# A new order of all stages in a transformer block on eight cores, with eight of the hyperbolic passes on the vector engine instead of five

## The chip, the cores and the metric

The kernel runs on the eight cores of one Trainium2 chip. Each core works on one of eight sequences of 1024 tokens with 128 channels, and no core waits for another. The time is that of the slowest core, in device microseconds. A core has five engines, each with an instruction list of its own that it works through strictly in order: TensorE (PE; its weight loads are PEld), the vector engine (DVE), ScalarE (ACT), GpSimd (POOL) and the queue that issues the DMAs (SP). They wait for each other through semaphores.

## What is computed

```python
x = x + layernorm(attn(layernorm(x)))
x = x + layernorm(ffn(layernorm(x)))

# attn: q, k, v of 16 heads of 8 channels, rotary embedding on q and k, causal
heads 0..5    softmax(q k / sqrt(8)) v
heads 6..9    inner = q k - tq tk,  tq = sqrt(1/curv + |q|^2), tk alike
              arg   = max(-curv * inner, 1 + 1e-7)
              dis   = sqrt(1/curv) * arccosh(arg)
              softmax(1 / (1e-6 + dis)) v            # the hyperbolic heads
heads 10..15  softmax(sqrt(8) * qn kn) v,  qn = q/|q|, kn = k/|k|
y = concat(heads) @ proj_w.T + proj_b
# ffn: relu(x @ W1q.T + b1) @ W2q.T + b2, W1q and W2q rounded to -1, 0, 1
```

## The kernel before

The 16 heads are worked in four groups of four: groups 0, 1 and 2 hold the ordinary heads, group 3 the hyperbolic ones. Queries stand in two chunks of 512, keys in blocks of 128. A chunk and a key block up to the diagonal make a step: 4 steps for the first chunk (widths 512, 384, 256 and 128) and 8 for the second (512 five times, then 384, 256, 128), 12 in all (`STEPS`, `span`).

For an ordinary group and a step, `fill` lets TensorE write the scores to a bank of PSUM (`psS`, L631, L634), ScalarE takes their exponential into `Pt` (L798), and `pv` adds the weighted sum in `psO` (L643). The softmax subtracts the row maximum, which has to be known first: the `max` stages compute the scores once more the other way round (PE L690, L693) and the vector engine reduces them (L1047). `m_split` (L1094 to L1103) splits the maxima of a chunk into three bf16 parts, `mts` transposes them (PE L618, DVE L1108), and four DMAs (L598) write them as extra rows of `QA`, so that the next fills subtract them. No fill of a group and chunk starts before its rows have landed.

For the hyperbolic group each of the 12 steps is a *pass* that goes round the engines on one of four tiles `Rt`:

- `hs`: scores (PE L663) to `Ut` (DVE L967); `hv`: u(u+2) into `Rt` (DVE L974, called V in the text)
- `h_ln`, `h_root`: the square root as Ln and Exp (ACT L803, L807), then the **root addition** `add_root` (L460)
- `h_cosh`: Ln (ACT L811), then the **distance** `distance` (L464, four instructions)
- `h_lnd`, `h_inv`: the inverse as Ln and Exp (ACT L815, L819), then the **shift** by the row maximum `mB` (L471), and on a diagonal step a mask on GpSimd (L1286)
- `h_exp`: the exponential (ACT L826), `h_pv`: the weighted sum (PE L643)

Root addition, distance and shift can each run on GpSimd or on the vector engine; the table `CHOICE` says which, for each pass. `mB` is the row maximum of four heads spread over all partitions (PE L708, DVE L1087), one copy for each head; a shift waits for all four.

The end, `yT`, `proj`, `c_mid`, `c_norm`, `cT`, `f1`, `f2` and `c_out`, takes the tokens in four pieces (4, 2, 1 and 1 blocks of 128): projection (PE L724), layer norms, and the two products of the feed-forward part (PE L737, L746).

What sets the order: `ORDER`, a list of 454 stages by name. `in_order` turns it into `STAGES`, where a name stands for the next unit of its kind. Every engine walks through the same list and issues its own share of each stage. So the place of a word sets, for each engine that has a share in it, what stands ahead of it. Two PSUM banks (`psM`) are used in turn by all stages in `IN_BANKS`, in the order of the list; TensorE cannot go on to a unit until the one two before it has been read out.

Of the kernel before, what the change touches and what calls it, by code (L numbers as in the profile page):

```python
# [168 lines left out]


ORDER = """
a_stats*2 a_norm*2 fills xT qkv*4 n_power xT square n_root qkv*2 n_scale qkv*2 split*2 part*2 w_abs n_term square
n_term hterm w_tern n_power n_root load n_scale w_tot split*2 part hterm part hs*5 fill*2 hv hs max_h*5 hs h_ln max1*3
max_h*4 max1 hs h_root hs h_cosh hv max_h h_ln max_h hs hv h_root fill*2 max1 pv h_ln fill hm_u max1 hm_root hm_dist
hs hm_split h_root h_ln load hv m_split1 pv*2 h_cosh load h_lnd load h_cosh fill max_h mts1 max_h*2 hs*3 fill h_root
fill mth max0*2 h_lnd*2 h_cosh mb*2 h_inv hs fill*2 pv mb*2 h_inv*2 oev max0*2 h_lnd fill*2 pv max_h h_inv max_h pv
max_h*2 ot max_h h_exp fill hs max_h fill max0 pv*2 hs*2 max_h*2 h_exp fill hs fill oev h_pv hv pv fill*2 h_pv h_ln hv
fill max_h h_root fill pv*2 ot max1 max0*3 h_ln max0 h_root max0*2 fill max0 fill max_h*2 pv h_exp max_h hs*3 max_h
h_exp max_h*2 fill*2 hs m_split0 h_cosh*2 max1 h_pv*2 mts0 hv pv*2 hs fill*2 max_h hs h_ln max_h*2 pv*2 hs*2 h_root
max_h*2 h_lnd max_h fill*2 oev max_h*2 h_lnd max_h max0 fill*2 max1*3 hm_root pv hm_u h_cosh max1 hm_dist h_ln hv  # L180
hm_split h_root fill h_lnd max1 fill h_inv max1*3 pv mth hs*2 max1*4 m_split1 mb*2 h_cosh mts1 mb*2 pv h_inv hs h_lnd
h_inv oev_h ot fill*2 pv oev max0*2 fill max0*2 fill max0 pv max0*2 pv h_exp*2 ot_h max0 hs fill h_pv fill*3 hv hs*3
h_inv h_exp max0 h_ln h_exp max0 h_root max0 h_pv max0*7 fill hs max0 ot h_ln fill hv pv*2 max0*4 fill max0*2 h_root
yT m_split0 pv fill*2 mts0 proj h_cosh pv*2 h_cosh h_pv fill*2 pv fill*2 h_lnd oev c_mid pv fill*2 hs*2 h_inv hs fill
c_norm h_lnd fill hv pv cT fill h_pv ot f1 h_inv h_ln*2 hv f1*2 h_exp f1 h_root*2 pv*2 fill*2 h_cosh f2 h_exp fill*2
h_cosh h_pv pv h_pv pv h_lnd h_inv oev_h oev fill*2 h_lnd ot ot_h yT pv*2 oev h_inv h_exp*2 proj h_pv oev_h ot ot_h yT
oev c_mid h_pv oev_h ot ot_h c_norm proj yT cT proj c_mid*2 f1 c_norm*2 f1 f2 cT*2 c_out*2 f1*2 f2*2 c_out*2
"""
# [1150 lines left out]
```

## Time and profile before

| what | before |
| --- | --- |
| median of 3 runs | 259.84 us (259.01 to 261.25) |
| the profiled run | 259.53 us |
| span of its slowest core (core 0) | 257.7 us |
| spans of the eight cores | 252.3 to 257.7 us |
| DVE busy on core 0 | 190.5 us (74%) |
| PE busy | 184.4 us (72%) |
| ACT busy | 181.0 us (70%) |
| POOL busy | 153.3 us (59%) |

Busy time is that of instructions that compute; an engine that waits, or whose sequencer works, is idle. In the chain of work that ended last PE has 39%, DVE 29%, ACT 8%, DMA 8%, POOL 5% of the span: no engine holds it alone.

### The profile page before, as it was taken

To read this page: it belongs to the slowest core of one execution; us is meant where nothing else is said; L and a number is where in the kernel's file an instruction comes from. 1 tells how busy PE (TensorE), PEld (TensorE's weight loads), DVE (VectorE), ACT (ScalarE), POOL (GpSimd) and SP (SyncE) were. 2 spreads that over 40 slices of the span, in tenths; PEclk is the share of its full clock that TensorE was granted. 3 is DMA by queue.
4 is the path that set the end of the run, shared out by engine and by line. 5 is a ranking of instruction groups with operands and counts; after the bars stand their busy time and mean duration, and the time that the engine had idled before them with its cause. 6 is when DMAs were issued, how large, how long until landed. Compare 5 with 4: busy or idle time off the path is not lost.

```text
span 257.7 us, 3629 instructions; the slowest of 8 cores (252.3 to 257.7 us)
## 1 busy us (share of the span) xinstructions
PE 184.4 (72%) x1114; PEld 79.7 (31%) x1114; DVE 190.5 (74%) x431; ACT 181.0 (70%) x190; POOL 153.3 (59%) x137
## 2 busy tenths in 40 slices
...
DMA packets 6356, 9.39 MB, mean 36 GB/s; under 512 B 886, under 2 KB 5342, under 8 KB 5762
## 3 DMA queue, kind: packets, MB, share of 16 engines
...
q8 instruction: 10, 0.16, 0.3%
...
## 4 chain that ended last, share of the span: by engine, by line
PE 39%; DVE 29%; ACT 8%; DMA 8%; issue 6%; POOL 5%; SPq 4%; POOLq 0%; DVEq 0%; ACTq 0%
PE psO L643 10%; DVE mx L1047 9%; PE psS L631 7%; PE psM L690 6%; DMA KA<-k_parts 4%; PE psM L618 3%; PE psM L746 3%; ACT Pt L798 3%; DVE Rt L974 3%; PE psM L737 3%; DVE Ut L967 2%; DMA x<-x 2%; DVE early L967 2%; PE psM L671 2%; PE psM L663 2%
## 5 line engine op out<-in xcount | busy, mean ns | idle before, releaser
L798 ACT ACTIVATE Pt<-psS 128x1024 f32<-128x1024 f32 (+2 forms) x60 | 53.9, 938 | 29.0 <-PE psS L634 19.7
L1047 DVE TENSOR_REDUCE mx<-psM 128x1 f32<-128x512 f32 (+3 forms) x96 | 59.2, 652 | 10.1 <-PE psM L690 5.8
L690 PE MATMUL psM<-KA,QA 128*128 128x512 bf16 (+3 forms) x120 | 40.5, 371 | 13.4 <-DVE mx L1047 7.5
L471 POOL TENSOR_TENSOR Rt<-Rt,mB 128x2048 f32<-128x2048 f32 (+3 forms) x11 | 39.0, 3546 | 18.3 <-ACT Rt L819 9.5
L631 PE MATMUL psS<-QA,KA 128*128 128x512 bf16 (+3 forms) x144 | 40.3, 367 | 1.6 <-ACT Pt L798 1.5
L460 POOL TENSOR_TENSOR Rt<-Rt,early 128x2048 f32<-128x2048 f32 (+1 forms) x5 | 20.6, 4129 | 27.4 <-ACT Rt L807 27.3
L464 POOL TENSOR_SCALAR Rt<-Rt,rcv 128x512 f32<-128x512 f32 (+3 forms) x40 | 27.4, 686 | 15.1 <-ACT Rt L811 12.4
L643 PE MATMUL psO<-Pt,V 128*32 128x512 f32 (+3 forms) x288 | 33.2, 560 | 0.9 <-ACT Pt L798 0.9
L663 PE MATMUL psM<-QA,KA 128*128 128x512 bf16 (+3 forms) x48 | 16.5, 399 | 13.4 <-issue 7.6
L690 PEld LDWEIGHTS psM<-KA,QA 128*128 128x128 bf16 x120 | 12.0, 103 | 43.3 <-DVE mx L1047 28.1
L631 PEld LDWEIGHTS psS<-QA,KA 128*128 128x128 bf16 x144 | 14.3, 107 | 21.7 <-issue 12.1
L811 ACT ACTIVATE Rt<-Rt 128x2048 f32<-128x2048 f32 (+3 forms) x12 | 17.6, 1483 | 4.6 <-POOL Rt L460 4.6
L634 PE MATMUL psS<-kb,identb 128*128 128x128 bf16 x96 | 20.3, 243 | 0.0
L803 ACT ACTIVATE Rt<-Rt 128x2048 f32<-128x2048 f32 (+3 forms) x12 | 17.7, 1488 | 3.5 <-DVE Rt L974 3.5
L826 ACT ACTIVATE Rt<-Rt 128x2048 f32<-128x2048 f32 (+3 forms) x12 | 17.7, 1490 | 2.8 <-POOL Rt L1286 1.6
L967 DVE TENSOR_SCALAR early<-psM 128x512 f32<-128x512 f32 x20 | 13.1, 684 | 7.7 <-PE psM L663 7.1
L693 PE MATMUL psM<-kb,identb 128*128 128x128 bf16 x80 | 18.4, 253 | 0.0
L815 ACT ACTIVATE Rt<-Rt 128x2048 f32<-128x2048 f32 (+3 forms) x12 | 17.7, 1482 | 0.2 <-DVE Rt L464 0.2
L819 ACT ACTIVATE Rt<-Rt 128x2048 f32<-128x2048 f32 (+3 forms) x12 | 17.7, 1487 | 0.0
L807 ACT ACTIVATE Rt<-Rt 128x2048 f32<-128x2048 f32 (+3 forms) x12 | 17.7, 1484 | 0.1
L460 POOL TENSOR_TENSOR Rt<-Rt,Ut 128x512 f32<-128x512 f32 (+2 forms) x5 | 15.8, 3159 | 2.4 <-ACT Rt L807 2.2
L1223 POOL TENSOR_TENSOR vare_c<-mv_c,epsln 128x1 f32<-128x1 f32 (+2 forms) x12 | 2.5, 206 | 21.0 <-DVE mv_c L946 21.0
...
## 6 DMA issues: line engine op xcount, KB each, us to landing
...
```

The costliest lines, as they stand in the source:

```text
L460: engine.tensor_tensor(tile(k), tile(k), Ut[k % 2][:, :, 0:span(k)[1]], ALU.add).then_inc(pass_done_by, 1)
L464: last = engine.tensor_scalar(tile(k)[:, h, :], tile(k)[:, h, :], rcv[:, h:h + 1], EPS_HYP, ALU.mult, ALU.add)
L471: engine.tensor_tensor(tile(k), tile(k), mB[:, :, t0 - HALF * c:t0 - HALF * c + w], ALU.subtract).then_inc(sub_done[place("shift", k)], 1)
L631: last = nc.tensor.matmul(o, keys(slot, s), queries(slot, t0, w), start=True, stop=not diag, skip_group_check=True)
L634: last = nc.tensor.matmul(o[:, 0:P], identb, mask_kq, start=False, stop=True, skip_group_check=True)
L643: last = nc.tensor.matmul(psO[32 * h:32 * h + 32, int(g == HYP_GROUP), o:o + w], V[:, s, VW * (G * g + h):VW * (G * g + h) + 32], tile[:, ...
L663: last = nc.tensor.matmul(misc(u)[:, w * h:w * h + w], keys(slot, STEPS[k][1]), queries(slot, t0, w), start=True, stop=True, skip_group_ch ...
L690: last = nc.tensor.matmul(o, queries(s, P * tb, P), KA[:, kh, s, 0:kn], start=True, stop=not diag, skip_group_check=True)
L693: last = nc.tensor.matmul(o[:, kn - P:kn], identb, mask_qk, start=False, stop=True, skip_group_check=True)
L798: nc.scalar.activation(Pt[:, n % PR, hr[0]:hr[1], 0:w], scores_of(i, hr[1] - hr[0], w), ACT.Exp).then_inc(s_free[i % 2], 1)
L967: nc.vector.tensor_scalar(Ut[k % 2][:, h0:h0 + nh, 0:w], misc(u)[:, 0:nh * w].rearrange("p (h t) -> p h t", h=nh), -1.0, ARG_MIN, ALU.mult ...
L1047: nc.vector.tensor_reduce(mx[:, kh, i0:i0 + ns, tb], misc(u)[:, 0:ns * kn].rearrange("p (s k) -> p s k", s=ns), AX.X, ALU.max).then_inc(fr ...
```

## The change

`ORDER` is another list of the same 454 stages, from the first word to the last, and `CHOICE` puts other passes on the vector engine: eight instead of five (root additions 1 and 11, distances 2, 7, 9 and 10, shifts 5 and 9). Five entries differ. No instruction is added or taken away but for those that change their engine. The first and the last lines of the list, two from the middle, and the table:

```diff
 ORDER = """
-a_stats*2 a_norm*2 fills xT qkv*4 n_power xT square n_root qkv*2 n_scale qkv*2 split*2 part*2 w_abs n_term square
-n_term hterm w_tern n_power n_root load n_scale w_tot split*2 part hterm part hs*5 fill*2 hv hs max_h*5 hs h_ln max1*3
+xT a_stats*2 a_norm fills a_norm qkv*4 square xT n_power n_root qkv*2 n_scale n_term qkv*2 split*2 part*2 n_term w_abs
+n_power square hterm n_root load n_scale w_tot split*2 hterm part*2 w_tern hs*5 fill*2 hv max_h*6 h_ln hs*2 h_root
...
-h_inv h_exp max0 h_ln h_exp max0 h_root max0 h_pv max0*7 fill hs max0 ot h_ln fill hv pv*2 max0*4 fill max0*2 h_root
-yT m_split0 pv fill*2 mts0 proj h_cosh pv*2 h_cosh h_pv fill*2 pv fill*2 h_lnd oev c_mid pv fill*2 hs*2 h_inv hs fill
+h_exp*2 h_root max0*6 hv h_pv pv ot_h max0 fill*2 h_ln h_pv max0*2 fill max0*2 fill max0 m_split0 pv ot h_root fill
+mts0 yT h_cosh fill*2 pv*2 proj pv*2 h_cosh fill oev fill*2 hs*2 pv hs c_mid h_lnd fill*3 h_inv fill h_ln hv*2 c_norm
...
-oev c_mid h_pv oev_h ot ot_h c_norm proj yT cT proj c_mid*2 f1 c_norm*2 f1 f2 cT*2 c_out*2 f1*2 f2*2 c_out*2
+c_mid ot oev_h proj ot_h c_norm c_mid yT cT proj c_mid f1*2 c_norm*2 f2 cT*2 f1*2 c_out*2 f2*2 c_out*2
 """
@@
 CHOICE = {
-    "add_root": [0, 1, 0, 0, 0, 0, 0, 0, 0, 0, 1, 0],
-    "distance": [0, 0, 0, 0, 0, 0, 0, 1, 0, 1, 0, 0],
-    "shift": [0, 0, 0, 0, 0, 1, 0, 0, 0, 0, 0, 0],
+    "add_root": [0, 1, 0, 0, 0, 0, 0, 0, 0, 0, 0, 1],
+    "distance": [0, 0, 1, 0, 0, 0, 0, 1, 0, 1, 1, 0],
+    "shift": [0, 0, 0, 0, 0, 1, 0, 0, 0, 1, 0, 0],
 }
```

Three places in the instruction lists, each before and after the change.

First the vector engine at `m_split` of group 0's second chunk (L1094 to L1103). Before:

```order
L974 SCALAR_TENSOR_TENSOR Rt<-Ut 128x4x384
L1047 TENSOR_REDUCE mx<-psM 128x1 x6
L1165 COPY xT<-psM 128x512
L1094 TENSOR_TENSOR mm<-mx 128x4x4
L1096 TENSOR_SCALAR msp<-mm 128x4x4
L1098 SCALAR_TENSOR_TENSOR mres<-mm,msp 128x4x4
L1101 CAST msp<-mres 128x4x4
L1103 TENSOR_TENSOR msp<-mres,msp 128x4x4
L1108 COPY mT<-psM 12x512
L1159 TENSOR_TENSOR xn<-psM,bp_sb 128x512
```

And now:

```order
L1047 TENSOR_REDUCE mx<-psM 128x1 x6
L1094 TENSOR_TENSOR mm<-mx 128x4x4
L1096 TENSOR_SCALAR msp<-mm 128x4x4
L1098 SCALAR_TENSOR_TENSOR mres<-mm,msp 128x4x4
L1101 CAST msp<-mres 128x4x4
L1103 TENSOR_TENSOR msp<-mres,msp 128x4x4
L1130 RECIPROCAL den<-psM 128x16
L1132 TENSOR_TENSOR yn<-psM,den 128x4x32
L1108 COPY mT<-psM 12x512
L1165 COPY xT<-psM 128x512
L1159 TENSOR_TENSOR xn<-psM,bp_sb 128x512
```

The split has moved ahead of the copy of yT, and in the list of stages ahead of ScalarE's `h_root` of pass 9, which releases GpSimd's root addition.

Then GpSimd from the shift of pass 8 to that of pass 11. Before:

```order
L1286 AFFINE_SELECT Rt<-Rt 128x4x128
L471 TENSOR_TENSOR Rt<-Rt,mB 128x4x384
L1286 AFFINE_SELECT Rt<-Rt 128x4x128
L460 TENSOR_TENSOR Rt<-Rt,Ut 128x4x128
L464 TENSOR_SCALAR Rt<-Rt,rcv 128x256 x4
L1223 TENSOR_TENSOR vare_c<-mv_c,epsln 128x4
L1225 TENSOR_TENSOR rstd_c<-vare_c,mhalf 128x4
L464 TENSOR_SCALAR Rt<-Rt,rcv 128x128 x4
L471 TENSOR_TENSOR Rt<-Rt,mB 128x4x256
L1286 AFFINE_SELECT Rt<-Rt 128x4x128
L471 TENSOR_TENSOR Rt<-Rt,mB 128x4x128
L1286 AFFINE_SELECT Rt<-Rt 128x4x128
```

And now:

```order
L1286 AFFINE_SELECT Rt<-Rt 128x4x128
L460 TENSOR_TENSOR Rt<-Rt,early 128x4x256
L1286 AFFINE_SELECT Rt<-Rt 128x4x128
L464 TENSOR_SCALAR Rt<-Rt,rcv 128x128 x4
L1223 TENSOR_TENSOR vare_c<-mv_c,epsln 128x4
L1225 TENSOR_TENSOR rstd_c<-vare_c,mhalf 128x4
L471 TENSOR_TENSOR Rt<-Rt,mB 128x4x256
L1286 AFFINE_SELECT Rt<-Rt 128x4x128
L471 TENSOR_TENSOR Rt<-Rt,mB 128x4x128
L1286 AFFINE_SELECT Rt<-Rt 128x4x128
```

Shift 9 (384 columns), root addition 11 (128) and distance 10 (256) have left, root addition 10 (256) has come.

Last ScalarE around the inverse of pass 5 (L815 is the logarithm, L819 the inverse, L811 the arccosh). Before:

```order
L815 ACTIVATE Rt<-Rt 128x2048
L798 ACTIVATE Pt<-psS 128x4x128
L819 ACTIVATE Rt<-Rt 128x2048
L811 ACTIVATE Rt<-Rt 128x2048
L819 ACTIVATE Rt<-Rt 128x2048
L815 ACTIVATE Rt<-Rt 128x2048
L819 ACTIVATE Rt<-Rt 128x2048
L798 ACTIVATE Pt<-psS 128x1024 x4
```

And now:

```order
L819 ACTIVATE Rt<-Rt 128x2048
L798 ACTIVATE Pt<-psS 128x4x128
L811 ACTIVATE Rt<-Rt 128x2048
L815 ACTIVATE Rt<-Rt 128x2048
L819 ACTIVATE Rt<-Rt 128x2048
L815 ACTIVATE Rt<-Rt 128x2048
L798 ACTIVATE Pt<-psS 128x1024 x3
L819 ACTIVATE Rt<-Rt 128x2048
```

Between the arccosh of pass 7 (L811) and the inverse of pass 5 (the L819 after it) the logarithm of pass 6 now stands.

## Rows read from the trace of the kernel before

**Rows 1.** The cores, two of eight: span and mean granted TensorE clock.

```profile
core 0: 257.7 us, clock 0.841
core 4: 252.4 us, clock 0.872
```

**Rows 2.** Busy time of the engines of core 0 in three stretches.

```profile
core 0: us, PE busy (x) PEld busy (x) DVE busy (x) ACT busy (x) POOL busy (x), PEclk, DMA share, GB/s
113.00:191.00 78.00, 61.53 (x390) 22.13 (x388) 69.97 (x123) 70.42 (x58) 49.63 (x21) 0.89 0.01 1
191.00:201.00 10.00, 7.04 (x58) 3.37 (x55) 7.91 (x20) 4.89 (x4) 5.02 (x4) 0.83 0.00 1
201.00:236.00 35.00, 29.43 (x226) 13.61 (x224) 20.27 (x59) 31.89 (x34) 25.86 (x27) 1.00 0.00 1
```

**Rows 3.** Vector engine: groups by form (L1094), then the timeline (start, length, instruction, wait).

```profile
L1094 DVE TENSOR_TENSOR mm<-mx 128x16 f32<-128x16 f32 x2 | 3.6, 1786 | 0.0
...
88.75 1.29 DVE L1087 COPY mB<-psM 128x512 f32<-128x512 f32 x2 [2.14 <-PE psM L708]
157.46 1.46 DVE L1087 COPY mB<-psM 128x512 f32<-128x512 f32 x2
159.02 2.29 DVE L471 TENSOR_TENSOR Rt<-Rt,mB 128x2048 f32<-128x2048 f32 x1
171.92 2.29 DVE L974 SCALAR_TENSOR_TENSOR Rt<-early 128x2048 f32<-128x2048 f32 x1 [0.75 <-PE psO L643]
191.03 3.41 DVE L1094 TENSOR_TENSOR mm<-mx 128x16 f32<-128x16 f32 x1
199.05 1.38 DVE L464 TENSOR_SCALAR Rt<-Rt,rcv 128x384 f32<-128x384 f32 x4
```

**Rows 4.** Timeline of GpSimd on core 0.

```profile
62.49 4.59 POOL L464 TENSOR_SCALAR Rt<-Rt,rcv 128x512 f32<-128x512 f32 x4 [2.04 <-ACT Rt L811]
...
159.05 11.15 POOL L471 TENSOR_TENSOR Rt<-Rt,mB 128x2048 f32<-128x2048 f32 x2 [6.02 <-DVE mB L1087]
...
190.97 3.44 POOL L460 TENSOR_TENSOR Rt<-Rt,Ut 128x1536 f32<-128x1536 f32 x1 [0.61 <-ACT Rt L807]
...
200.76 3.00 POOL L464 TENSOR_SCALAR Rt<-Rt,rcv 128x512 f32<-128x512 f32 x4
...
216.25 3.46 POOL L471 TENSOR_TENSOR Rt<-Rt,mB 128x1536 f32<-128x1536 f32 x1
220.66 2.03 POOL L460 TENSOR_TENSOR Rt<-Rt,Ut 128x512 f32<-128x512 f32 x1 [0.18 <-ACT Rt L807]
223.45 2.15 POOL L464 TENSOR_SCALAR Rt<-Rt,rcv 128x256 f32<-128x256 f32 x4 [0.76 <-ACT Rt L811]
```

**Rows 5.** Timeline of TensorE on core 0 behind the split.

```profile
195.54 0.38 PE L618 MATMUL psM<-identb,msp 128*12 128x128 bf16 x4 [2.96 <-DVE msp L1103]
195.86 1.16 PE L724 MATMUL psM<-wp_sb,xT 128*128 128x128 f32 x8
196.94 2.36 PE L643 MATMUL psO<-Pt,V 128*32 128x384 f32 x16
199.08 1.69 PE L643 MATMUL psO<-Rt,V 128*32 128x512 f32 x8
```

**Rows 6.** GpSimd's root addition of pass 4, core 0 and then core 4.

```profile
113.73 4.53 POOL L460 TENSOR_TENSOR Rt<-Rt,early 128x2048 f32<-128x2048 f32 x1 [8.94 <-ACT Rt L807]
...
108.50 4.53 POOL L460 TENSOR_TENSOR Rt<-Rt,early 128x2048 f32<-128x2048 f32 x1 [4.92 <-ACT Rt L807]
```

**Rows 7.** Timeline of ScalarE on core 0.

```profile
155.10 1.91 ACT L819 ACTIVATE Rt<-Rt 128x2048 f32<-128x2048 f32 x1
...
201.35 3.59 ACT L798 ACTIVATE Pt<-psS 128x512 f32<-128x512 f32 x4 [4.50 <-PE psS L634]
...
232.86 1.06 ACT L826 ACTIVATE Rt<-Rt 128x1024 f32<-128x1024 f32 x1 [0.69 <-POOL Rt L1286]
234.87 0.63 ACT L826 ACTIVATE Rt<-Rt 128x512 f32<-128x512 f32 x1 [0.95 <-POOL Rt L1286]
```

More of the change, by code:

```diff
@@ L171 @@
 ORDER = """
-a_stats*2 a_norm*2 fills xT qkv*4 n_power xT square n_root qkv*2 n_scale qkv*2 split*2 part*2 w_abs n_term square
-n_term hterm w_tern n_power n_root load n_scale w_tot split*2 part hterm part hs*5 fill*2 hv hs max_h*5 hs h_ln max1*3
-max_h*4 max1 hs h_root hs h_cosh hv max_h h_ln max_h hs hv h_root fill*2 max1 pv h_ln fill hm_u max1 hm_root hm_dist
-hs hm_split h_root h_ln load hv m_split1 pv*2 h_cosh load h_lnd load h_cosh fill max_h mts1 max_h*2 hs*3 fill h_root
-fill mth max0*2 h_lnd*2 h_cosh mb*2 h_inv hs fill*2 pv mb*2 h_inv*2 oev max0*2 h_lnd fill*2 pv max_h h_inv max_h pv
@@ L177 @@
[L177 to L181, printed above, removed]
@@ L182 @@
-h_inv oev_h ot fill*2 pv oev max0*2 fill max0*2 fill max0 pv max0*2 pv h_exp*2 ot_h max0 hs fill h_pv fill*3 hv hs*3
-h_inv h_exp max0 h_ln h_exp max0 h_root max0 h_pv max0*7 fill hs max0 ot h_ln fill hv pv*2 max0*4 fill max0*2 h_root
-yT m_split0 pv fill*2 mts0 proj h_cosh pv*2 h_cosh h_pv fill*2 pv fill*2 h_lnd oev c_mid pv fill*2 hs*2 h_inv hs fill
-c_norm h_lnd fill hv pv cT fill h_pv ot f1 h_inv h_ln*2 hv f1*2 h_exp f1 h_root*2 pv*2 fill*2 h_cosh f2 h_exp fill*2
-h_cosh h_pv pv h_pv pv h_lnd h_inv oev_h oev fill*2 h_lnd ot ot_h yT pv*2 oev h_inv h_exp*2 proj h_pv oev_h ot ot_h yT
@@ L187 @@
-oev c_mid h_pv oev_h ot ot_h c_norm proj yT cT proj c_mid*2 f1 c_norm*2 f1 f2 cT*2 c_out*2 f1*2 f2*2 c_out*2
+xT a_stats*2 a_norm fills a_norm qkv*4 square xT n_power n_root qkv*2 n_scale n_term qkv*2 split*2 part*2 n_term w_abs
+n_power square hterm n_root load n_scale w_tot split*2 hterm part*2 w_tern hs*5 fill*2 hv max_h*6 h_ln hs*2 h_root
+h_cosh max_h h_ln hs load max1*2 max_h*2 max1 hv max_h*2 hs*2 h_root hm_u hv fill pv fill*2 max1 hm_root pv hm_dist
+h_ln max1*2 hm_split hs h_root m_split1 hv fill load max_h mts1 max_h*3 hs*2 pv h_cosh*2 hs h_ln pv h_lnd*2 h_root
@@ new lines @@
+fill*2 mth h_cosh hs max0*2 fill h_inv*2 mb*4 fill*2 oev max0*2 h_lnd pv max_h*3 pv*2 h_inv max0 fill h_lnd fill ot
+h_inv max_h h_exp load hs*2 fill hs*2 pv oev h_exp max_h*3 h_pv fill*2 h_ln h_pv hv*2 fill*2 pv max0 pv ot max0 max1
+h_root max1 max0*2 max_h h_ln fill max_h*2 h_root fill max0 pv max_h*2 fill h_exp*2 max0 max_h*2 fill hs h_cosh hs*3
+h_pv*2 m_split0 hs*2 pv fill*2 h_cosh hv fill h_ln mts0 max0 fill pv*2 max1 max0*2 hs*2 h_root max1 pv max_h pv
+h_lnd*2 max_h*6 fill max_h*2 fill h_cosh oev fill hm_u hs hm_root max1 fill hv hm_dist max1*2 h_ln hm_split pv h_root
```

4 lines of the change are left out of this document (added).

## The prediction

> **What bounds the kernel.** I read the cores first, then busy time by stretch, then the waits, and last the timelines of the engines where they meet.
>
> The cores run the same program and end between 252 and 258 us [rows 1]. Core 0, the slowest, sets the time. It starts the root addition of pass 4 on GpSimd at 113.73, core 4 at 108.50 [rows 3, 6]. The gap of 5.2 us there is nearly the gap of the spans, 257.7 less 252.4 = 5.3. So what tells the cores apart lies before 113 us, and from there to the end all need the same 144.0 us (257.7 less 113.73, 252.4 less 108.50).
>
> From 113 to 191 us the vector engine is busy 69.97 of 78 us, ScalarE 70.42, PE 61.53, GpSimd 49.63 [rows 2]. Nobody is full, and the first two stand still for some 8 us each: they hand work to each other in fixed orders. The vector engine is the one most others wait for here (it frees the two PSUM banks of psM). From 201 to 236 ScalarE is busy 31.89 of 35 us: it sets the pace there. Between these stretches, 191 to 201, ScalarE is busy 4.89 of 10 us. That is the largest hole in the kernel.
>
> Its cause is in three rows. The vector engine starts `m_split` of the last maxima (L1094, 16 elements) at 191.03 and needs 3.41 us for it, while GpSimd's addition L460 runs from 190.97 for 3.44 us [rows 3, 4]: both end together. The two L1094 take 3.57 us in all (2 times 1786 ns) [rows 3], so the other took 0.16. TensorE stands 2.96 us at the transposes of these numbers [rows 5], and ScalarE 4.50 us until 201.35 [rows 7].
>
> **The change, part by part.** The sum is made against the profiled run's 259.53 us; the median of the three runs shown is 0.3 above it, and I add that at the end.
>
> *The last split.* Before, the root addition of pass 9 goes to GpSimd just ahead of `m_split`. Now `m_split` comes right behind the last maximum, and root 9 is computed after it; between the release of root 8's addition and the split the vector engine's list holds twelve maxima and a V pass. 3.41 less 0.16 = 3.25 us go. Ends: 0, if root 8's addition is late enough to be met instead, and 3.25. I take 3.25: the order now keeps them apart.
>
> *TensorE behind the split.* Before, the output projection (1.16) and three weighted sums (2.36 and 1.69) stand between the transposes and the fill that ScalarE waits for [rows 5]. Now two fills stand directly behind. ScalarE's hole of 4.50 exceeds the 3.25 by 1.25 us. Ends: 0 and 1.25; I take 0.6, since the rows of `mT` must still arrive by DMA before the next group's first fill.
>
> *Eight passes on the vector engine, before five.* Passes 2 and 10 of the distance and 9 of the shift come over from GpSimd, root 10 goes back, root 11 comes. Only distance 2 falls where the vector engine is the one waited for. Four instructions of 384 columns took 1.38 us [rows 3], 256 columns cannot cost more: 1.0 us. Ends: 0 (in one of its gaps) and 1.38.
> Its partner is GpSimd, which at that time works at distance 1. When the vector engine ran L974 beside a distance pass, GpSimd's four instructions took 4.59 us against 3.00 when alone [rows 4]: they do not run side by side. What goes for one goes for the other, so distance 2 may wait for the pieces of distance 1, which at 384 of 512 columns last three quarters of 3.00, 2.3 us.
> By the Trainium skill (SBUF — State Buffer, Who interferes with whom) the two share a port pair, and whoever issues first holds it for its whole instruction. By that rule the term would be +1.0 plus what is left of distance 1, up to 3.3 in all, not +1.0.
> I take +1.0 and keep 3.3 as the upper end.
>
> *The last passes.* GpSimd loses shift 9 (3.46), root 11 (2.03) and distance 10 (2.15), and gets root 10, which at 1024 columns is half of a 4.53 us pass, 2.3 [rows 4, 6]. That is 5.3 us less in front of its last two shifts. The vector engine is busy only some 20 of 35 us there (20.27) [rows 2], so the work it takes over is covered. ScalarE waits for these shifts 0.69 and 0.95 us before its last two exponentials [rows 7]. It is itself busy 31.89 of 35 us, and its work is unchanged, so more than these 1.64 us cannot come out, whatever GpSimd saves. Ends 0 and 1.64; I take 1.3, as TensorE is near full there too (29.43 of 35). If that cover went (a vector engine that is late with distance 10), f2's bias addition, queued right behind it, would be late next.
>
> *The first hyperbolic round.* Before, TensorE cannot give the third copy of the row maxima (mB) until a fill and a weighted sum are done: the vector engine waits 2.14 us at 88.75 [rows 3]. Now all four stand in a row, so shifts 0 to 3 on GpSimd start sooner. But V of pass 4 waits for the vector engine's own queue, which holds the same maxima as before. Ends 0 and 2.14, I take 0.7. The moves ahead of 50 us (terms earlier, the second load of groups 0 and 1 behind the first `mT`) change no transfer that is waited for long: 0. That load is hidden behind 30 us of other work; without that cover it would cost its own landing.
>
> *The middle, 113 to 191.* The same passes and maxima in another order; on GpSimd the sequence is row for row the same. I take 0. The ends: below, 8 us (all idle time of the vector engine gone); above, the meetings of the two engines priced under the rivals.
>
> Sum: -3.25 -0.6 +1.0 -1.3 -0.7 = -4.85. 259.53 less 4.85 is 254.7; with the 0.3 of the median **255.0 us**. This case alone reaches from 252.5 to 257.
>
> **The rivals.** One per cent, 2.6 us, is about what a measurement tells from no change: below 257.2 is faster, above 262.4 slower.
>
> *A meeting at shift 4 and 5 eats the gain.* Both wait for the fourth mB copy; shift 4 is GpSimd's, shift 5 the vector engine's. Before, ScalarE had finished pass 5's inverse (155.10 plus 1.91) before the copies ended (157.46 plus 1.46), so the vector engine was first at 159.02, and GpSimd lost: its two passes took 11.15 us, not 9.06 [rows 3, 4, 7]. Now ScalarE has the logarithm of pass 6 ahead of that inverse, 1.9 us later. If the inverse ends behind the copies, GpSimd goes first, and the vector engine with its whole queue (two oev copies, the maxima of group 0) stands for the 4.53 us of a pass [rows 6]. 255.0 plus 4.5: 259.5 us, no change.
> The page named above says "Issue order, not op shape, decides who blocks", which is this rival; in the rows of before both outcomes occur.
>
> *Slower: the port meetings return in the middle and repeat.* The same mechanism at `hv` of pass 8. Before it comes ahead of pass 7's inverse; now behind it, so that GpSimd's shift 7 can have started. Another 4.53 us on a queue with 8 us of slack in 78. With the meeting at shift 4/5 that is 9.1: 264.1 us. The point from which it decides is two lost meetings of full width (7.4 us in all). For it: the order of the list no longer keeps these pairs apart. Against it: before, shift 5 and L974 of pass 8 took 2.29 us each, as long as such a pass takes alone, and L1094 is the one row that shows a wait of full width [rows 3].
>
> *More than the sum.* The early loss of core 0 against core 4, 5.2 us, comes with the lower granted clock of the two (0.841 and 0.872, [rows 1]). If the new order, with maxima in larger groups and mB in one run, spares the slowest core 3.5 of it: 251.5 us.
>
> *No effect*, because the order is remade by something else, is out: each engine runs its list as printed.
>
> **How the numbers follow.** The forecast has 0.45, the meeting at shift 4/5 0.24, the slower case 0.17, the larger gain 0.14. Faster: nearly all of the first (0.42) and the fourth: 0.56. Slower: the third and a little of the second: 0.19. Same: 0.25. The range takes in the first two cases and parts of both others: 250.5 to 262.5, which leaves 0.1 above and under 0.1 below.
>
> **What the new profile would show.** L1094 of the second chunk at 0.2 us instead of 3.41, and no ScalarE wait above 1 us at the fill behind it. ScalarE without waits for GpSimd before its last two exponentials. The stretch from pass 4's root addition to the end at some 139 to 140 us instead of 144.0. Shift 5 on the vector engine at 2.3 us, not 6.8, and L974 of passes 8 and 9 at 2.3 and 1.75. If these L974 or shift 5 show 4 us or more, the forecast is wrong by that mechanism; if all are short and the time is still above 258, the vector engine's waits for TensorE in the middle have grown, which I put at 0.

## The result: slower by 5.8 per cent

The changed kernel takes 274.42 us (median of 4 runs, 272.15 to 275.27), the kernel before 259.42 beside it: 1.058 times as long, 95% interval 1.051 to 1.065. The forecast was 255.0, with 262.5 as the upper end. Some executions of every kernel here are longer at a lower granted clock, and the ratios with their intervals are taken from the others alone, while the medians are of all.

The page of the changed kernel, its span and busy time (before: 257.7 us, DVE 190.5, ACT 181.0):

```profile
span 270.4 us, 3628 instructions; the slowest of 8 cores (267.0 to 270.4 us)
PE 181.5 (67%) x1114; PEld 79.5 (29%) x1114; DVE 205.1 (76%) x440; ACT 180.9 (67%) x190; POOL 145.7 (54%) x128
```

ScalarE does the same work. The vector engine shows 14.6 us more, and the passes that came to it (shift 9 with 1.75 us, distances 2 and 10 with 1.33 and 1.14, less 0.75 as the shorter root 11 replaces root 10) explain some 3.5 of them. Most of the rest is time in which an instruction had begun and could not go on: 8.5 us more at L974 and 6.3 at L951, less 3.2 at the last L1094.

**Where it went.** Five instructions cut each core's time into stretches. The numbers are medians over the eight cores of the profiled run, in us; where a run of the table beneath is named in a later section, its numbers are these.

| from .. to | before | after | e2 | e4 | e13 | e6 | e9 | e7 | e8 | e14 |
| --- | --- | --- | --- | --- | --- | --- | --- | --- | --- | --- |
| root addition 4 (L460) .. shift 5 on DVE (L471) | 45.3 | 45.3 | 45.3 | 45.3 | 45.3 | 45.3 | 45.3 | 45.3 | 45.3 | 45.3 |
| .. end of the last L1094 | 35.4 | 37.5 | 37.5 | 35.8 | 31.1 | 32.2 | 32.2 | 37.5 | 35.4 | 35.4 |
| .. norm of the first piece (L951) | 14.0 | 18.8 | 18.8 | 18.8 | 18.3 | 17.6 | 14.9 | 15.6 | 17.5 | 14.0 |
| this norm, four instructions | 1.1 | 7.7 | 1.1 | 1.1 | 1.1 | 1.1 | 1.1 | 1.1 | 7.7 | 5.3 |
| .. end of the last exponential (L826) | 26.0 | 24.9 | 24.6 | 25.4 | 24.6 | 25.8 | 25.8 | 25.8 | 25.6 | 27.6 |
| .. end | 22.2 | 24.4 | 23.9 | 23.6 | 22.9 | 21.9 | 21.6 | 24.0 | 26.1 | 23.8 |
| root addition 4 .. end | 143.9 | 158.7 | 152.7 | 150.0 | 143.3 | 143.9 | 140.7 | 149.3 | 157.6 | 151.3 |

(Each row has its own median, so a column's sum can miss the last row by some tenths, by more where the cores differ.) The forecast expected 139 to 140 in the last row. 14.8 us more than before come from four of the stretches: 2.1, 4.8, 6.6 and 2.2, less 1.1.

**The meetings.** The vector engine's timeline in the changed kernel, core 0 (start and duration in us, engine, line, operation, tiles and shape; in brackets the idle time before, and what ended it):

```profile
156.02 2.29 DVE L471 TENSOR_TENSOR Rt<-Rt,mB 128x2048 f32<-128x2048 f32 x1
168.94 6.44 DVE L974 SCALAR_TENSOR_TENSOR Rt<-early 128x2048 f32<-128x2048 f32 x1 [0.33 <-PE psO L643]
183.03 5.92 DVE L974 SCALAR_TENSOR_TENSOR Rt<-Ut 128x1536 f32<-128x1536 f32 x1 [0.83 <-PE psO L643]
194.40 0.18 DVE L1094 TENSOR_TENSOR mm<-mx 128x16 f32<-128x16 f32 x1
201.08 0.69 DVE L1159 TENSOR_TENSOR xn<-psM,bp_sb 128x512 f32<-128x512 f32 x1 [3.66 <-PE psM L724]
213.39 7.70 DVE L951 TENSOR_SCALAR xn<-x,mv_c,rstd_c 128x128 f32<-128x128 f32 x4 [0.91 <-POOL rstd_c L1225]
229.57 1.75 DVE L471 TENSOR_TENSOR Rt<-Rt,mB 128x1536 f32<-128x1536 f32 x1
```

and GpSimd's, same core:

```profile
156.05 11.14 POOL L471 TENSOR_TENSOR Rt<-Rt,mB 128x2048 f32<-128x2048 f32 x2 [5.78 <-DVE mB L1087]
168.70 4.53 POOL L471 TENSOR_TENSOR Rt<-Rt,mB 128x2048 f32<-128x2048 f32 x1 [1.51 <-DVE mx L1047]
182.80 4.53 POOL L460 TENSOR_TENSOR Rt<-Rt,early 128x2048 f32<-128x2048 f32 x1 [9.57 <-ACT Rt L807]
197.02 3.46 POOL L460 TENSOR_TENSOR Rt<-Rt,Ut 128x1536 f32<-128x1536 f32 x1 [9.69 <-ACT Rt L807]
212.02 1.33 POOL L1225 TENSOR_TENSOR rstd_c<-vare_c,mhalf 128x4 f32<-128x4 f32 x1
213.33 4.51 POOL L471 TENSOR_TENSOR Rt<-Rt,mB 128x2048 f32<-128x2048 f32 x1
218.65 2.34 POOL L460 TENSOR_TENSOR Rt<-Rt,early 128x1024 f32<-128x1024 f32 x1
231.45 0.63 POOL L1286 TENSOR_SCALAR_AFFINE_SELECT Rt<-Rt 128x512 f32<-128x512 f32 x1 [10.46 <-DVE Rt L471]
```

Read the starts in pairs. 168.70 and 168.94, 182.80 and 183.03, 213.33 and 213.39: three times GpSimd is first, here by 0.24 us or less, and three times the vector engine ends only after GpSimd has. L974 of pass 8 ends at 175.38, 2.15 us after shift 7 (173.23): it did nearly all of its own work behind it. L974 of passes 8 and 9 alone take 2.29 (pass 8, [rows 3]) and 1.75 (pass 9, below), so 4.15 and 4.17 us are waiting. At shift 5 the vector engine still is first, by 0.03 us (156.02 against 156.05), as before. Its pass takes 2.29, and GpSimd's two shifts take 11.14 us, as they took 11.15 before ([rows 4]). All eight cores show the same three pairs (core 4: 6.43, 5.54 and 7.69 us). GpSimd's lead is not always so small: at L974 of pass 9 it is 0.6 us on the other seven cores, and at that of pass 8 it is 0.64 on core 1. There the wait is shorter by as much as the lead is longer, 3.7 to 3.8 us.

The third pair is of another kind. GpSimd computes the rstd (ends 213.35) for which the vector engine's norm waits, and the next instruction in GpSimd's list is shift 8, whose input is there. What releases the norm also starts the shift, so the norm is met whenever the inverse of pass 8 is done by then. The four short instructions, 1.1 us of work, last 7.70. Taken one by one on core 0 they last 4.54, 0.33, 0.65 and 2.40 us: the first stands for the shift, two pass behind it (217.85 to 218.76), and the fourth begins at 218.68, 0.03 us after GpSimd's root addition of pass 10, and stands for that.

By the Trainium skill (SBUF — State Buffer, Who interferes with whom) `tensor_scalar` is among the operations that can take the pair shared with GpSimd. The 7.70 us agree. L1047, which reads PSUM, shows no such wait: six of 512 columns took 3.77 us at 163.53 while GpSimd ran a shift, and three took 1.92 at 192.44 while it stood still.

**What stood behind the norm.** TensorE and ScalarE, same core:

```profile
195.69 0.38 PE L618 MATMUL psM<-identb,msp 128*12 128x128 bf16 x4
199.89 1.16 PE L724 MATMUL psM<-wp_sb,xT 128*128 128x128 f32 x8
221.23 1.08 PE L618 MATMUL psM<-kc,xn 128*128 128x128 f32 x4 [8.87 <-DVE xn L951]
223.14 5.72 PE L737 MATMUL psM<-xT,w_sb 128*128 128x512 f32 x8 [0.83 <-issue]
220.53 1.47 ACT L819 ACTIVATE Rt<-Rt 128x1536 f32<-128x1536 f32 x1
231.07 1.02 ACT L798 ACTIVATE Pt<-psS 128x1024 f32<-128x1024 f32 x1 [9.08 <-PE psO L643]
```

TensorE stands 8.87 us at the transposes of the normed piece (cT) with the next fills and weighted sums queued behind, ScalarE 9.08 us for one of these sums (L643). Shift 9, which the change gave to the vector engine, is behind the norm and the four copies of f1 in its list and starts only at 229.57. The windows of the same core (busy time and count of PE, PEld, DVE, ACT and POOL, then the granted clock) show what the hole does to TensorE:

```profile
200.00:210.00 10.00, 7.34 (x58) 3.14 (x62) 8.33 (x25) 9.60 (x10) 4.52 (x7) 1.00 0.01 2
210.00:220.00 10.00, 2.36 (x18) 0.43 (x18) 8.99 (x12) 8.96 (x9) 8.94 (x5) 0.83 0.00 0
220.00:230.00 10.00, 7.94 (x24) 3.50 (x28) 5.12 (x7) 1.99 (x2) 0.99 (x1) 0.66 0.00 0
```

The clock falls from 1.00 to 0.66, and f1's eight matmuls after the hole take 5.72 us at a mean of 0.69. In the kernel before they took 4.25 at 1.00. Its rows for that, for V of pass 9 and for the norm and shift 8, core 0, three engines:

```profile
184.22 1.75 DVE L974 SCALAR_TENSOR_TENSOR Rt<-Ut 128x1536 f32<-128x1536 f32 x1
208.40 1.11 DVE L951 TENSOR_SCALAR xn<-x,mv_c,rstd_c 128x128 f32<-128x128 f32 x4
210.54 4.55 POOL L471 TENSOR_TENSOR Rt<-Rt,mB 128x2048 f32<-128x2048 f32 x1 [2.45 <-ACT Rt L819]
213.36 4.25 PE L737 MATMUL psM<-xT,w_sb 128*128 128x512 f32 x8
```

There the norm was over 1.0 us before the shift began.

### The profile page after: what moved, and what is told of

The parts are those of the page before. It is cut to its first block, busy times and chain, and to the rows that moved or that the text cites. A ratio compares the mean times of both kernels' runs of the same rounds, so it can differ in the third digit from the quotient of the medians.

```text
span 270.4 us, 3628 instructions; the slowest of 8 cores (267.0 to 270.4 us)
## 1 busy us (share of the span) xinstructions
PE 181.5 (67%) x1114; PEld 79.5 (29%) x1114; DVE 205.1 (76%) x440; ACT 180.9 (67%) x190; POOL 145.7 (54%) x128
## 4 chain that ended last, share of the span: by engine, by line
DVE 39%; PE 37%; issue 9%; ACT 7%; POOL 3%; DMA 2%; SPq 1%; POOLq 0%; DVEq 0%; ACTq 0%
DVE mx L1047 11%; PE psO L643 10%; PE psM L690 5%; DVE Rt L974 5%; PE psS L631 4%; DVE xn L951 4%; PE psM L737 4%; PE psM L618 4%; PE psM L671 3%; PE psM L746 3%; DVE Ut L967 3%; DVE early L967 2%; DMA x<-x 2%; PE psM L663 2%; POOL Rt L460 2%
## 5 line engine op out<-in xcount | busy, mean ns | idle before, releaser
L1047 DVE TENSOR_REDUCE mx<-psM 128x1 f32<-128x512 f32 (+3 forms) x96 | 59.2, 653 | 8.2 <-PE psM L693 5.5
L690 PE MATMUL psM<-KA,QA 128*128 128x512 bf16 (+3 forms) x120 | 39.6, 359 | 16.6 <-DVE mx L1047 10.3
L460 POOL TENSOR_TENSOR Rt<-Rt,early 128x2048 f32<-128x2048 f32 (+1 forms) x6 | 23.2, 3859 | 34.1 <-ACT Rt L807 34.1
L631 PE MATMUL psS<-QA,KA 128*128 128x512 bf16 (+3 forms) x144 | 39.2, 356 | 3.1 <-ACT Pt L798 3.1
L471 POOL TENSOR_TENSOR Rt<-Rt,mB 128x2048 f32<-128x2048 f32 (+3 forms) x10 | 35.4, 3548 | 9.2 <-DVE mB L1087 6.9
L643 PE MATMUL psO<-Pt,V 128*32 128x512 f32 (+3 forms) x288 | 31.1, 520 | 1.0 <-DVE oev L1125 1.0
L464 POOL TENSOR_SCALAR Rt<-Rt,rcv 128x512 f32<-128x512 f32 (+2 forms) x32 | 23.3, 727 | 12.0 <-ACT Rt L811 9.9
L663 PE MATMUL psM<-QA,KA 128*128 128x512 bf16 (+3 forms) x48 | 15.8, 378 | 18.5 <-DVE mx L1047 8.3
L811 ACT ACTIVATE Rt<-Rt 128x2048 f32<-128x2048 f32 (+3 forms) x12 | 17.7, 1481 | 7.0 <-POOL Rt L460 7.0
L460 POOL TENSOR_TENSOR Rt<-Rt,Ut 128x2048 f32<-128x2048 f32 (+2 forms) x4 | 13.8, 3444 | 14.3 <-ACT Rt L807 14.3
L826 ACT ACTIVATE Rt<-Rt 128x2048 f32<-128x2048 f32 (+3 forms) x12 | 17.3, 1480 | 1.0 <-POOL Rt L1286 1.0
L819 ACT ACTIVATE Rt<-Rt 128x2048 f32<-128x2048 f32 (+3 forms) x12 | 17.6, 1479 | 0.0
L618 PE MATMUL psM<-kc,xn 128*128 128x128 f32 x16 | 4.2, 382 | 20.1 <-DVE xn L951 19.6
L815 ACT ACTIVATE Rt<-Rt 128x2048 f32<-128x2048 f32 (+3 forms) x12 | 17.5, 1478 | 0.0
L693 PE MATMUL psM<-kb,identb 128*128 128x128 bf16 x80 | 16.4, 230 | 0.0
```

The lines of the kernel that those rows point to most:

```text
L460: engine.tensor_tensor(tile(k), tile(k), Ut[k % 2][:, :, 0:span(k)[1]], ALU.add).then_inc(pass_done_by, 1)
L464: last = engine.tensor_scalar(tile(k)[:, h, :], tile(k)[:, h, :], rcv[:, h:h + 1], EPS_HYP, ALU.mult, ALU.add)
L471: engine.tensor_tensor(tile(k), tile(k), mB[:, :, t0 - HALF * c:t0 - HALF * c + w], ALU.subtract).then_inc(sub_done[place("shift", k)], 1)
L631: last = nc.tensor.matmul(o, keys(slot, s), queries(slot, t0, w), start=True, stop=not diag, skip_group_check=True)
L643: last = nc.tensor.matmul(psO[32 * h:32 * h + 32, int(g == HYP_GROUP), o:o + w], V[:, s, VW * (G * g + h):VW * (G * g + h) + 32], tile[:, ...
L663: last = nc.tensor.matmul(misc(u)[:, w * h:w * h + w], keys(slot, STEPS[k][1]), queries(slot, t0, w), start=True, stop=True, skip_group_ch ...
```

## The experiments

Fifteen kernels. Ratios are to the kernel before on the same chip, with their 95% interval. Diffs give the words of `ORDER` that move, in the list's own order.

**e1, the table alone undone.**

```diff
-    "add_root": [.. 0, 1],  "distance": [0, 0, 1, .. 1, 0],  "shift": [.. 1, 0, 0],
+    "add_root": [.. 1, 0],  "distance": [0, 0, 0, .. 0, 0],  "shift": [.. 0, 0, 0],
```

> The new order with the old CHOICE: the three entries that came over to the vector engine (distance 2, shift 9, distance 10) and root 11 are back on GpSimd, root 10 back on the vector engine. Theory M (three meetings of the vector engine with a GpSimd pass, at L974 of pass 8, L974 of pass 9 and L951 of the first piece, make the kernel slow): none of the three pairs depends on the table, so all three L stay at 6.4, 5.9 and 7.7 us and the time stays within 2 us of the changed kernel's 274.4. Rival T (the passes moved to the vector engine do it, shift 9 above all, which stands behind the four f1 evacuations and ends only at 231.3): ScalarE's hole of 9.08 us at L798 and GpSimd's of 10.46 us shrink, and the time falls by 6 us or more, to 268 or less.

272.24 us, 1.057 (1.049 to 1.065). Both L974 as slow (6.44, 5.88), the norm 5.6 us in the median: with root 10 off GpSimd only the shift is left to wait for. So the order makes the loss, not the table. From root addition 4 to the end e1 takes 157.0 us, 1.7 less than the changed kernel: the norm is 2.1 us shorter, but the stretch to the last exponential 1.0 longer, so the passes that moved do save GpSimd something there. In time at the end the two can't be told apart. Root addition 4 starts at 109.4 in the median core, in the changed kernel at 109.5.

**e2, the norm's meeting removed.**

```diff
-h_lnd fill*3 h_inv fill h_ln hv*2 c_norm
+h_lnd fill*4 h_ln h_inv hv*2 c_norm
```

> The changed kernel with one word moved: the inverse of pass 8 (h_inv) behind one more fill and the logarithm of pass 10, so that GpSimd's shift 8 is released some 2 us later, after the vector engine has begun the norm of the first piece. Theory M: L951 takes 1.1 us instead of 7.70, TensorE's hole of 8.87 us before cT shrinks to about 2.3, ScalarE's of 9.08 with it, and the time falls by 5 to 6.5 us, to 268 to 269.5. Rival T: the norm becomes short, but ScalarE then waits for something else of that stretch (shift 9 behind f1) and the time falls by less than 2 us.

266.61 us, 1.036 (1.029 to 1.043). Vector engine and GpSimd, core 5:

```profile
215.36 1.11 DVE L951 TENSOR_SCALAR xn<-x,mv_c,rstd_c 128x128 f32<-128x128 f32 x4 [0.91 <-POOL rstd_c L1225]
217.87 4.52 POOL L471 TENSOR_TENSOR Rt<-Rt,mB 128x2048 f32<-128x2048 f32 x1 [2.54 <-ACT Rt L819]
```

Shift 8 now comes 2.5 us after the norm begins, and 6.0 us of the 14.8 are gone by the table above.

**e3 and e4, the meetings in the middle, first try** (e4 with the edit of e2).

```diff
-max0 h_exp max0*5 pv h_inv max0 hv h_pv fill*2 pv max0 fill h_ln hs*4 h_exp*2 h_root max0*6 hv h_pv
+max0 h_exp max0*5 pv max0 hv h_pv*2 fill*2 h_inv pv max0 fill h_ln hs*4 hv h_exp*2 h_root max0*6
```

> The changed kernel with the first two meetings taken apart: the inverse of pass 7 behind the two fills that follow, V of pass 9 (with the weighted sum of pass 5 that it waits for) ahead of the maxima. Theory M: L974 of passes 8 and 9 take 2.3 and 1.75 us instead of 6.44 and 5.92, and the 8.3 us that the vector engine was blocked come out of the time but for what ScalarE's own queue holds back: 5 to 8 us, to 266.5 to 269.5. Rival S (the block fell in slack, as the forecast took the middle to be): less than 2 us. The meeting at L951 may shift, as everything ahead of it does: if it is still met, 7.7 us stay in there.

> Both edits together, all three meetings taken apart. Theory M: the two savings add, 10 to 14 us, to 260.5 to 264; what is left against the kernel before (259.4) is then the tail and the queue behind the f1 evacuations. Rival T or S: 270 or more.

e3: 272.55 us, 1.055 (1.044 to 1.066). e4: 265.25 us, 1.037 (1.024 to 1.051). Both gained less than was expected, for one reason. The second V of e3, vector engine and GpSimd of core 0:

```profile
176.18 5.52 DVE L974 SCALAR_TENSOR_TENSOR Rt<-Ut 128x1536 f32<-128x1536 f32 x1
175.56 4.52 POOL L471 TENSOR_TENSOR Rt<-Rt,mB 128x2048 f32<-128x2048 f32 x1 [7.04 <-DVE Ut L967]
```

Pass 8's V ran free (2.29 in all cores), but the delayed shift 7 met pass 9's V, which I had moved ahead. One meeting was gone, the other had only changed its partner.

**e13, the middle, second try** (e4 with V of pass 9 left behind the six maxima).

```diff
-h_ln hs*4 hv h_exp*2 h_root max0*6
+h_ln hs*4 h_exp*2 h_root max0*6 hv
```

> The changed kernel with the edits of e4, but V of pass 9 left at its place behind the six maxima; only the weighted sum of pass 5, which it waited for, comes earlier. By the trace of e4 shift 7 then ends some 4 us before the root addition of pass 8 starts, and V stands between the two. Theory M (the meetings in the middle are worth what they block, once both are really gone): L974 of passes 8 and 9 at 2.3 and 1.75 us, from shift 5 to the last split 32 to 33.5 us instead of 37.5, and from the root addition of pass 4 to the end 146 to 148 us in the median core, where e4 has 150.0 and the changed kernel 158.7. Rival S (a slack in the middle swallows them): both short and 149.5 or more.

261.03 us, 1.010 (1.004 to 1.016). The same engine, core 5:

```profile
174.20 2.29 DVE L974 SCALAR_TENSOR_TENSOR Rt<-early 128x2048 f32<-128x2048 f32 x1 [0.33 <-PE psO L643]
183.24 2.39 DVE L974 SCALAR_TENSOR_TENSOR Rt<-Ut 128x1536 f32<-128x1536 f32 x1
```

V of pass 9 starts 3.77 us after shift 7, whose 4.54 us are then nearly over, and waits only 0.64 us. From shift 5 to the split it takes 31.1 us instead of 37.5: the two meetings cost 6.4 of the 8.3 us that the vector engine stood in them. With the norm's meeting out too, root addition 4 to the end takes 143.3 us in the median, 15.4 less than in the changed kernel and as long as before, and yet the kernel is 1 per cent behind the one before. That last per cent is not settled. Three of the eight cores took 25.3 to 25.9 us for the last stretch, the others 22.6 to 22.9; and core 5, the slowest of the profiled run, lost its time ahead of root addition 4, which it starts at 116.0 against 109.1 in the median core.

**e5, the first piece earlier.**

```diff
-mts0 yT h_cosh fill*2 pv*2 proj pv*2 h_cosh fill oev fill*2 hs*2 pv hs c_mid
+mts0 yT h_cosh proj fill*2 pv*4 h_cosh fill oev fill*2 c_mid hs*2 pv hs
```

> The changed kernel with two words moved: the projection of the first piece ahead of the two fills and weighted sums that now stand before it, and c_mid of that piece ahead of the three score copies of passes 10 and 11. Theory L (the norm is met because it comes 4.8 us later after the last split than before: 18.8 us instead of 14.0, and shift 8 has its own clock): the norm of the first piece starts 2 us or more earlier, before ScalarE has the inverse of pass 8, takes 1.1 us, and the time falls by the 7.8 us of the meeting and 1 to 2 more, to 265 to 266. Rival Q: the vector engine still waits for ScalarE's logarithm of pass 9 (it ends at 202.3 in the profile of the changed kernel, with root 9 on GpSimd ahead of it) before it comes to c_mid, so the norm moves by under 1 us and is met as before: 273 to 275.

273.46 us, 1.052 (1.044 to 1.060): the time of rival Q, though the norm did not stay where it was but came 1.9 us later (20.8 us behind the split). On core 1 the vector engine waited 3.02 us for ScalarE's logarithm of pass 9, then 2.86 at V of pass 11 for a weighted sum, and the norm (5.39 us) met shift 8 all the same. So it did on seven cores. On core 0 it just got through, by 0.1 us at its fourth instruction:

```profile
217.03 1.11 DVE L951 TENSOR_SCALAR xn<-x,mv_c,rstd_c 128x128 f32<-128x128 f32 x4
217.90 4.64 POOL L471 TENSOR_TENSOR Rt<-Rt,mB 128x2048 f32<-128x2048 f32 x1 [5.86 <-ACT Rt L819]
```

From root addition 4 to the end this core takes 152.8 us, the seven others 158.5 to 159.9. The same instructions in the same launch: the meeting at the norm is worth some 6 us.

**e6, the last split alone, in the kernel before.**

```diff
-max0*2 h_root yT m_split0 pv fill*2 mts0
+max0*2 yT m_split0 pv fill h_root fill mts0
```

> The kernel before with one word moved: ScalarE's h_root of pass 9 behind the next fill, so that GpSimd's root addition starts after the vector engine has begun the last m_split. It tests the first term of the forecast by itself. Theory F (the term is right): L1094 takes 0.2 us instead of 3.41 and the time falls by up to 3.25 us, to about 0.988 of the kernel before. Rival G (the gain is given back, because root 9, the logarithm of pass 9 and the distance on the vector engine come later by the same 1.5 to 3 us and the norm of the first piece stands behind them): L1094 is short and the time stays within 1 us, 0.996 to 1.004.

260.72 us, 0.997 (0.991 to 1.003): no change. Core 6:

```profile
192.25 0.17 DVE L1094 TENSOR_TENSOR mm<-mx 128x16 f32<-128x16 f32 x1
200.46 3.02 DVE L464 TENSOR_SCALAR Rt<-Rt,rcv 128x384 f32<-128x384 f32 x4 [3.13 <-ACT Rt L811]
195.44 3.47 POOL L460 TENSOR_TENSOR Rt<-Rt,Ut 128x1536 f32<-128x1536 f32 x1 [3.86 <-ACT Rt L807]
```

The split is 3.2 us sooner, and the next stretch 3.6 longer: root 9 comes later, ScalarE's logarithm behind it too, and the distance of pass 9 stands ahead of c_mid in the vector engine's list and waits 3.13 us.

**e9, the same with root 9 on the vector engine.**

```diff
-max0*2 h_root yT m_split0 pv
+max0*2 yT m_split0 h_root pv
@@
-    "add_root": [0, 1, 0, 0, 0, 0, 0, 0, 0, 0, 1, 0],
+    "add_root": [0, 1, 0, 0, 0, 0, 0, 0, 0, 1, 1, 0],
```

> The kernel before with the root addition of pass 9 on the vector engine, right behind the last m_split. Theory G (taking the last split out of the meeting pays only if root 9 does not come later for it; with root 9 behind the fill it was given back to the hundredth): L1094 takes 0.2 us, the five instructions of the split 1.2, the root addition of 1536 columns some 1.75 us more, so it ends about 0.5 us before the 194.41 of GpSimd's, and split and transposes come 3 us earlier. The time falls by 1 to 3 us, to 0.988 to 0.996 of the kernel before. Rival N (nothing in that stretch reaches the end): 0.998 to 1.002.

256.73 us, 0.986 (0.979 to 0.993): 1.4 per cent faster than the kernel before. Core 4:

```profile
192.72 0.17 DVE L1094 TENSOR_TENSOR mm<-mx 128x16 f32<-128x16 f32 x1
193.71 1.75 DVE L460 TENSOR_TENSOR Rt<-Rt,Ut 128x1536 f32<-128x1536 f32 x1
```

Here the split's 3.2 us stay: 140.7 from root addition 4 to the end.

**e7 and e8, the two splices.**

> The first 357 stages of the new order with the last 97 of the old (both lists hold the same set of stages at that point, the copy oev of group 1), and the old table from there. The middle with its two meetings at L974 and the late projection stay new; the end is old, with c_mid and c_norm ahead of the score copies and V of passes 10 and 11. Theory E (the end, from c_mid of the first piece on, holds most of the loss): L951 of the first piece takes 1.1 us, and the time is 260 to 264. Rival H (the first part holds it): 268 or more.

> The other splice: the first 357 stages old, the last 97 new, the new table from there. No meeting at L974 of passes 8 and 9, L1094 of the last split met as before. Theory E: the new end loses 8 to 11 us by itself, as the norm of the first piece stands behind five more vector instructions (3.7 us) and meets shift 8: L951 of 4 us or more, time 266 to 270. Rival H: 262 or less.

e7 (new, then old): 265.58 us, 1.021 (1.007 to 1.034). e8 (old, then new): 273.41 us, 1.052 (1.042 to 1.062). The new end by itself costs 13.7 us (157.6 against 143.9). It brings the meeting (6.6) and a norm that starts 3.5 later, as three score copies, V of pass 10 and V of pass 11 (3.8 us together on core 0 of the changed kernel) stand ahead of it. The rest is the last stretch, 3.9, less 0.4 before it. e7 shows what that stretch is made of. Its cores 0 and 1, windows of 10 us (busy time and count of each engine, then the granted clock):

```profile
core 0 of [0, 1, 2, 3, 4, 5, 6, 7], span 257.1 us
236.00:246.00 10.00, 8.58 (x27) 6.48 (x27) 4.91 (x21) 2.34 (x6) 3.65 (x9) 0.50 0.01 2
core 1 of [0, 1, 2, 3, 4, 5, 6, 7], span 256.0 us
236.00:246.00 10.00, 7.66 (x33) 5.72 (x34) 6.19 (x28) 2.34 (x6) 3.98 (x10) 0.69 0.01 2
```

The same instructions take 24.0 us after the last exponential on six cores and 21.5 on cores 1 and 6: 0.50, the lower of TensorE's two levels for all of the window, against 0.69. For the changed kernel itself that is not shown: its last stretch has 90 matmuls at a granted clock of 0.81, before it has 76 at 0.85, and which of the two makes the 2.2 us is open. Why some cores fall and others don't, no run shows.

**e10 and e14, one stage moved in the kernel before, to plant the meeting.**

```diff
-h_lnd oev c_mid pv fill*2 hs*2 h_inv hs fill c_norm
+h_lnd h_inv oev c_mid pv fill*2 hs*3 fill c_norm          (e10)
+h_lnd oev c_mid h_inv pv fill*2 hs*3 fill c_norm          (e14)
```

> The kernel before with one word moved: ScalarE's inverse of pass 8 ahead of two fills, so that GpSimd's shift 8 can start behind the rstd of the first piece instead of 2.4 us after it. Nothing else of the change is in it. Theory E (the meeting at the norm makes the loss of the new end): the shift starts within 0.7 us of the norm's first instruction, the other three pieces of the norm stand for its 4.5 us, L951 takes 5 us or more, and the time rises by 3 to 7 us (1.012 to 1.027). Rival H: the norm is slow but the time rises by under 1 us.

> The kernel before with one word moved: ScalarE's inverse of pass 8 directly behind c_mid of the first piece, so that on GpSimd the rstd comes first and shift 8 follows on its heels. Theory E: the shift starts 0.2 to 0.5 us after the first of the norm's four instructions, the others stand behind it, L951 takes 4.5 to 6 us instead of 1.1, the next V and the transposes behind it come as much later, and from root 4 to the end it takes 148 to 152 us instead of 143.9. Rival H: L951 as slow, the end later by under 1.5 us, because ScalarE has other work there. If the norm is not met (all four pieces through in 1.1 us), the run tells nothing of the two but that the margin is that small.

e10: 270.95 us, 1.043 (1.036 to 1.050). It planted something else: with `h_inv` ahead of `c_mid` shift 8 is ahead of the rstd in GpSimd's list, and the norm waited 6.96 us for it:

```profile
216.74 1.11 DVE L951 TENSOR_SCALAR xn<-x,mv_c,rstd_c 128x128 f32<-128x128 f32 x4 [6.96 <-POOL rstd_c L1225]
```

e14: 264.64 us, 1.028 (1.019 to 1.037), 7.4 us more from root addition 4 to the end. Core 0, both engines:

```profile
207.01 5.33 DVE L951 TENSOR_SCALAR xn<-x,mv_c,rstd_c 128x128 f32<-128x128 f32 x4
207.48 4.52 POOL L471 TENSOR_TENSOR Rt<-Rt,mB 128x2048 f32<-128x2048 f32 x1 [0.78 <-ACT Rt L819]
```

One stage moved past five others costs the kernel before half of what the whole new order costs. Of the 7.4 us the norm itself has 4.2, the stretch up to the last exponential 1.6 and the last one 1.6. The inverse that was moved also comes ahead of a weighted sum and two fills, and how much of the two 1.6 that makes was not tested.

**e11, e12, e15, what of the change is worth keeping.** e11: stages 1 to 166 new with distance 2 on the vector engine, the rest old; e12: that and e9; e15: the first 357 new, with the edits of e13 in the middle and of e9, the rest old.

> The first 166 stages of the new order (up to the logarithm of pass 4; distance 2 on the vector engine) and the old order and table behind them. Theory: the front is the one part of the change that gains; the root addition of pass 4 starts 1.7 us earlier in the median core, and from there to the end it takes 143.9 us as before: 0.990 to 0.996. Rival: the stages behind 166 depend on what the front leaves, and the gain is gone by shift 5: 0.998 or more.

> New front and root 9 on the vector engine together, the candidate for a kernel faster than both. If both edits hold and add: 0.979 to 0.990. If only one holds: 0.990 to 0.996.

> What is left of the new order once each named cause is out: the first 357 stages new with both middle meetings taken apart and the root addition of pass 9 on the vector engine behind the split, the last 97 old with the old table. If the named causes are all there is: 140 to 141.5 us from root 4 to the end, as e9 has, and 0.983 to 0.993 of the kernel before. If something unnamed remains in the new middle: 143 or more, and 1.0 or more.

e11: 261.20 us, 1.008 (1.005 to 1.012). e12: 257.89 us, 0.993 (0.989 to 0.997). e15: 260.45 us, 1.006 (1.001 to 1.010). The front gains nothing. The start of root addition 4 differs more between runs of one front than between fronts (medians 109.1 to 112.4 with the new one, 109.1 to 113.1 with the old), and e12 is not ahead of e9. e15 missed its 0.993: in the profiled execution (262.12 us) it takes 19.1 us from split to norm on the median core and 17.5 on cores 1 and 2. A row of its core 0 shows a cause:

```profile
197.11 0.69 DVE L1159 TENSOR_TENSOR xn<-psM,bp_sb 128x512 f32<-128x512 f32 x1 [4.75 <-PE psM L724]
```

The projection still stands behind fills and weighted sums, and the vector engine waits 4.75 us for it (3.14 on core 1, which is the 1.6 between the two), with distance 9 and all of c_mid queued behind. In its core 6 the norm was met again (5.37 us).

## Why the prediction was wrong, step by step

*The last split, -3.25.* The row came out as foretold (0.18 us), the gain at the end did not: e6 has 3.2 before and 3.6 given back after. I costed root 9's delay at nothing and didn't say what waits for it: ScalarE's logarithm of pass 9, then the distance on the vector engine, then c_mid. e9 shows the term is real where root 9 is not delayed.

*TensorE behind the split, -0.6.* Wrong sign. I followed the fills, which ScalarE waits for, and not the projection they were put ahead of. It now starts 199.89, 4.2 us after the transposes at 195.69; before, 0.3 us after them (195.86 and 195.54, [rows 5]). With the later place of c_mid and the norm this is the 4.8 us between split and norm: 3.2 by the order of the end (18.8 less the 15.6 of e7), 1.6 by what is ahead of it.

*Distance 2, +1.0.* Its four instructions take 1.33 us at 79.18 beside distance 1 on GpSimd, where the same shape takes 1.14 with GpSimd idle at its start (distance 10, at 233.59). So it was not made to wait for what was left of distance 1. What it costs at the end is not shown: e1, without it, starts root addition 4 only 0.1 us sooner, but such starts differ by more between runs.

*The last passes, -1.3.* The stretch to the last exponential is 1.1 us shorter, 1.0 of it by the table (e1), and ScalarE doesn't wait for GpSimd before its last two. But "the vector engine is busy only some 20 of 35 us there, so the work it takes over is covered" was wrong: a mean over 35 us says nothing of a list. Shift 9 stood behind f1, and the mask behind it waited 10.46 us.

*First hyperbolic round, -0.7.* Not seen: e11 is slower by 0.8 per cent, and its root addition 4 starts at 112.4, within what runs of the old front show.

*The middle, 0.* This is the step that failed first: I put at nothing what stands between root addition 4 and the split. It is +2.1, made of +6.4 (the two meetings, by e13), -3.2 (the split, by e6) and -1.1 (31.1 of e13 against 32.2 of e6: without its meetings the new middle is the shorter one).

*The rival "slower".* Right in mechanism, and right in that `hv` of pass 8 would be lost to shift 7; 264.1 us and 0.17 were too low. The chances did not fit each other either: 0.19 for more than 262.4 us, but only 0.1 for more than 262.5. I had looked at V of pass 8 alone and took pass 9's 1.75 as safe. The larger miss is that I had no term for the norm: it is 6.6 us longer, and e2 gets 6.0 of the 14.8 back by freeing it. That is where the same mechanism costs most in one place, and there the order list said it would happen: rstd and shift 8 stand next to each other on GpSimd. The profile of before had the warning, a norm that ended 1.0 us before shift 8 began. The meeting at shift 4 and 5 did not come: the vector engine was first by 0.03 us.
